# Attention scores computed in four row groups of TensorE, with work moved about the step to the second layer and unread matmuls placed in six waits

## The chip, the cores and the metric

The kernel runs on one core of one Trainium2 chip. The metric is the device time of one execution in microseconds (us); of several executions the median is taken.

## The reference, cut to what matters

x has 2 rows of 2048 tokens with 128 features. There are two layers, each followed by residual adds and layer norms.

- Layer 0, attention: `phi(x Wq)`, `phi(x Wk)` with `phi = elu + 1`, and `x Wv`, for 16 heads of 8 features. Per chunk of 128 tokens and per head, `A = (q k^T) * tril`, `num = A v + q S`, `den = sum(A) + q z`, `out = num / den`, and then S and z grow by the chunk's `k^T v` and `sum k`. Then `out Wo + bo`, the residual and a layer norm give x1.
- Layer 0, feed-forward: x1 is rounded to int8 with **one scale for the whole tensor**, `max|x1| / 127`, multiplied with int8 weights, scaled back, plus a bias; residual and layer norm give x2.
- Layer 1, recurrence: four gates f, i, o, z of x2; `c = f c + i z` along the tokens; `h = o tanh(layernorm(c))`; residual and layer norm give x3.
- Layer 1, feed-forward: two of 8 experts per token plus a shared expert, 176 and 352 hidden units; residual and layer norm.

## The kernel before, in words

One program; each engine has its own instruction list, written out by hand, and the lists meet at semaphores. The tokens are cut into 8 tiles of 512 (NT = 8), a tile into 4 chunks of 128 (SUB = 4, NC = 32 chunks). There are three stages:

1. **Attention** (`attn_tile` on each engine). For chunk c, PE turns the sums of chunk c-1 (`sums_turned`, L1564), multiplies q by the running state (`from_state`, L1539), multiplies the masked scores by v (`attend`, L1550, 16 fp32 matmuls, which are 32 instructions, into two column groups of 64), adds the first half's keys (`from_first_half`, L1545), and then works ahead: the scores of chunk c+1 (`score`, L1506), the output transposed and projected for chunk c-1 (`attn_transposed`, L1571, `out_project`, L1576), keys times values of chunk c+1 (`key_values`, L1521). In chunks 0 to 3 of a tile it also makes V, Q, K and the turned K of the next tile, and turns x of the tile after (`project_v`, `project_q`, `project_k`, `k_transposed`, `x_transposed`, L1474 to L1504).
   The scores of all 16 heads come from full-height matmuls: `q_quad` holds q four times, each copy with zeros outside its 32 features (ACT, `quads_apart`, L494; zeroed by POOL, L771), and `k_heads` holds k with zeros outside a head (two products on DVE, L1022, two on POOL, L802). Per half chunk there are two matmuls of 256 and 128 columns into one bank, then one mask product on DVE (`mask`, L1035, 128x384). The two halves of a chunk are apart on PE: the first ahead of `attn_transposed`, the second after the projections.
   DVE's order in a chunk is `normalise` (L1060), the q or k feature map, `add_state`, mask, `keep_values` (L1042), mask, `residual` (L1076) of the chunk before; ACT copies the sums and the turned output, and in between prepares the next tile's values (`own_values`, L481, 16 copies a tile); POOL splits the feed-forward weights, adds `bo`, makes its part of `k_heads` and the low part of x.
   In chunk 0, PE also turns the gate weights, the int8 weights and three rows of biases (`weights_turned`, `rows_spread`, L1459 to L1472) and waits for ACT's copies of them (L1611 to L1616).
2. **The step to the second layer.** At the end of attention DVE finds the largest |x1| (`last_largest`, L1104, `largest`, L1117, L1176 to L1188), PE turning it once (L1692). `ramp` (L238) is a list written out by hand that takes tiles 0 and 1 through int8 feed-forward, gates, recurrence and norms (`recur`, `quantise`, `emit`, with step numbers) until tile 0 can start the last feed-forward. POOL adds the feed-forward bias to x1 (`recur` step 0, L898) and takes the rounding constant off again (`quantise` step 9, L917).
3. **The expert feed-forward** (`moe_tile`), with recurrence work of later tiles between the blocks; `up` (L1736) makes the two products of a block, three matmuls of 512 columns each.

Waits stand in the lists: an engine does nothing behind a wait until it is met. PSUM has 8 banks; before, scores take banks 0 and 1, V and K bank 2, the turned output and its projection bank 3, x, Q and turned K bank 5.

Of the kernel before, what the change touches and what calls it, by code (L numbers as in the profile page):

```python
# [12 lines left out]
P = 128  # L13
# [9 lines left out]
def build_program(nc, x_in, Wq, Wk, Wv, Wo, bo, W8, w8_scale, ffn_bias, Wgates, gate_bias,  # L23
# [34 lines left out]
    with ExitStack() as ctx:  # L58
# [12 lines left out]
        SCORES = QUADS * (HALF + 32)  # L71
# [6 lines left out]
        ones_row = sb("ones_row", [1, P])  # L78
        minus_half = sb("minus_half", [P, SUB])
# [20 lines left out]
        x1_b = sb("x1_b", [P, SUB, E])  # L100
# [28 lines left out]
        q_quad = [sb1(f"q_quad{p}", [P, QUADS, TILE]) for p in range(2)]  # L129

        scores = [sb1(f"scores{h}", [P, SCORES]) for h in range(2)]
        causal = scores[0][:, 0:HALF]
# [75 lines left out]
        pb = [bank(f"bank{n}", [P, 512]) for n in range(8)]  # L208
        ps_scores = pb[0:2]
        ps_xqt = pb[5]  # L210
        ps_vk = pb[2]
# [3 lines left out]
        ps_attnT = pb[3][:, 0:P]  # L215
        ps_wo = pb[3][:, P:2 * P]
# [17 lines left out]

        def x1T_bank(t):
            return pb[7] if t < 3 else pb[6]

        def ramp(recur, emit, begin, quantise=None):  # L238
# [4 lines left out]
            def rounded(t, *steps):  # L243
                for step in steps:
                    if quantise:
                        quantise(t, step)

            def first(*steps):
                for step in steps:
                    recur(0, step)  # L250

            def second(*steps):
                for step in steps:
                    recur(1, step)

# [31 lines left out]
            out(15, 16, 17)  # L287
            second(20, 21, 22)
# [14 lines left out]
            "q_ready k_ps expk_ready expk_min k_ready v_ps v_ready ktok_ps ktok_ready kfirst_zero kheads_v kheads_p "  # L303
# [22 lines left out]
        def state_slot(c):  # L326

            return 2 if starts_row(c) else c % 2

# [97 lines left out]
        def _(act):  # L427
            def weights_out(b):

                act.wait_ge(s["w_tr"], b + 1)  # L430
                nc.scalar.activation(wT[:, 4 * b:4 * b + 4, :], pb[(0, 3)[b]][:].rearrange("p (n c) -> p n c", n=4),
                                     ACT.Copy).then_inc(s["w_tr_copied"], 1)

            def rows_out():

                act.wait_ge(s["w_tr"], 3)
                act.wait_ge(s["rows_bc_ps"], 1)
                nc.scalar.activation(w8T[:], pb[7][:, 0:P], ACT.Copy).then_inc(s["w8T_ready"], 1)
                nc.scalar.activation(rows_bc[:], pb[7][:, P:4 * P].rearrange("p (n c) -> p n c", c=P), ACT.Copy)\
                  .then_inc(s["rows_bc_ready"], 1)  # L440

            def front_x(t):
# [3 lines left out]
                nc.scalar.activation(xT[:], ps_xqt[:], ACT.Copy).then_inc(s["xT_ready"], 1)  # L446
                act.wait_ge(s["k_ps"], t)
                nc.scalar.activation(xT_hi[:], ps_xqt[:], ACT.Copy).then_inc(s["xThi_ready"], 1)  # L448

            def front_v(t, p):  # L450
                act.wait_ge(s["v_ps"], t + 1)
                if t > 1:
# [4 lines left out]
                                     ps_vk[:].rearrange("p (n d) -> p n d", d=D), ACT.Copy)\  # L457
                  .then_inc(s["v_ready"], 1)

            def front_q(t):  # L460
                act.wait_ge(s["q_ps"], t + 1)
                act.wait_ge(s["q_ready"], t)
                nc.scalar.activation(exp_q[:], ps_xqt[:], ACT.Exp).then_inc(s["expq_ready"], 1)

            def front_k(t):
                act.wait_ge(s["k_ps"], t + 1)
                act.wait_ge(s["k_ready"], t)
                nc.scalar.activation(exp_k[:], ps_vk[:], ACT.Exp).then_inc(s["expk_ready"], 1)

            def front_ktok(t, p):  # L470
# [5 lines left out]
                nc.scalar.activation(k_tok[p][:].rearrange("p s d -> p (s d)"), ps_xqt[:], ACT.Copy)\  # L476
                  .then_inc(s["ktok_ready"], 1)
                nc.scalar.activation(k_first[p][0:HALF].rearrange("p s d -> p (s d)"), ps_xqt[0:HALF, :], ACT.Copy)\
# [14 lines left out]

            def quads_apart(t, p):  # L494
                act.wait_ge(s["q_ready"], t + 1)
                if t > 1:
                    act.wait_ge(s["score_ps"], 2 * SUB * (t - 1))
                else:
                    act.wait_ge(s["quad_zero"], p + 1)
                for g in range(QUADS):  # L500
                    rows32 = slice(32 * g, 32 * g + 32)
# [1342 lines left out]
```

## Time and profile before

| | us |
|---|---|
| runs | 557.93, 559.96, 560.76; median 559.96 |
| the profiled execution, its own time | 560.35 |
| its span, first to last instruction | 558.5 |
| PE busy | 490.5 (88%) |
| PE weight loads busy | 400.4 (72%) |
| DVE busy | 408.4 (73%) |
| ACT busy | 343.4 (61%) |
| POOL busy | 301.1 (54%) |

The profile is of one execution. A busy PE counts matmuls that overlap as one stretch. The granted clock is a share of TensorE's full clock: 1.00 is 2.4 GHz and 0.50 is 1.2 GHz.

### The profile page before, as it was taken

Reading aid. Unit: us, or ns where it says so; the run is one execution under the profiler, and the core shown is the slowest. Engines: PE = TensorE matmul, PEld = TensorE weight load, DVE = VectorE, ACT = ScalarE, POOL = GpSimd, SP = SyncE. Lnnn points to the kernel's source line nnn. Section 1 sums busy time; section 2 is a strip of 40 time slices with the busy share of each in tenths; the row PEclk is TensorE's granted clock in tenths of the full one; section 3 lists DMA queues with packets and bytes.
Section 4 is the critical chain, followed back from the end, with each engine's and each line's share of the span. In section 5 each row is a group of like instructions: output and inputs, shape, how many; then the busy total and the mean of one; then the engine's idle time right before and its main releaser. Section 6 shows DMA issues by size and latency. Waiting matters only on the chain.

```text
span 558.5 us, 11291 instructions
## 1 busy us (share of the span) xinstructions
PE 490.5 (88%) x3468; PEld 400.4 (72%) x3468; DVE 408.4 (73%) x1148; ACT 343.4 (61%) x740; POOL 301.1 (54%) x403
## 2 busy tenths in 40 slices
PE   4789999999999435779999999999999999999993
PEld 3669989999999323557776767777777767777771
DVE  2446877887788776459678878977877887888672
ACT  3756877877783104355766666667667657756552
POOL 6741552652553223157576667677576676567561
PEclk9779999999999757589999999999999999999996
DMA  5510000000000000000000000000000000000001
GB/s 152 128 39 3 20 3 21 22 7 15 2 2 3 1 0 1 1 0 2 0 2 1 20 1 2 21 0 1 20 2 1 20 1 2 19 1 19 2 0 38
DMA packets 15056, 8.27 MB, mean 15 GB/s; under 512 B 1587, under 2 KB 14998, under 8 KB 14998
## 3 DMA queue, kind: packets, MB, share of 16 engines
q1 hardware_dynamic: 14998, 7.56, 5.1%
q8 instruction: 28, 0.46, 0.3%
q14 instruction: 30, 0.25, 0.1%
HBM read 5.46 MB, written 2.10 MB: 14 GB/s over the span
## 4 chain that ended last, share of the span: by engine, by line
PE 48%; ACT 13%; issue 13%; DVE 12%; POOL 11%; POOLq 1%; DMA 0%; SPq 0%; ACTq 0%; DVEq 0%
PE bank L1455 7%; PE bank L1457 7%; PE bank L1451 7%; PE bank L1456 7%; PE bank L1515 6%; POOL hid_lo L934 5%; PE bank L1533 5%; PE bank L1558 4%; POOL rstd L889 3%; ACT x L570 3%; ACT v_own L490 2%; ACT hid_hi L667 2%; PE bank L1527 2%; DVE cell L1252 2%; PE bank L1485 2%
## 5 line engine op out<-in xcount | busy, mean ns | idle before, releaser
L934 POOL TENSOR_TENSOR hid_lo<-hid,hid_hi 128x512 fp32r<-128x512 f32 (+1 forms) x111 | 143.6, 1294 | 101.3 <-ACT hid_hi L667 97.9
L1455 PE MATMUL bank<-x3T_hi,w_hi 128*128 128x512 f32 (+1 forms) x224 | 94.5, 422 | 0.0
L1457 PE MATMUL bank<-x3T_hi,w_lo 128*128 128x512 f32 (+1 forms) x224 | 89.3, 399 | 0.0
L1456 PE MATMUL bank<-x3T_lo,w_hi 128*128 128x512 f32 (+1 forms) x224 | 89.3, 398 | 0.0
L1374 DVE TENSOR_TENSOR gu<-bank,w_bc 128x512 f32<-128x512 f32 x88 | 60.6, 689 | 34.2 <-PE bank L1457 32.2
L1378 DVE TENSOR_TENSOR hid<-gu,bank 128x512 f32<-128x512 f32 x88 | 60.5, 688 | 21.7 <-ACT bank L656 19.2
L656 ACT ACTIVATE bank<-bank 128x512 f32<-128x512 f32 x88 | 51.8, 589 | 35.5 <-PE bank L1457 35.4
L667 ACT ACTIVATE hid_hi<-hid 128x512 fp32r<-128x512 f32 (+1 forms) x112 | 69.9, 624 | 4.6 <-DVE hid L1382 4.2
L1515 PE MATMUL bank<-q_quad,k_heads 128*128 128x256 f32 (+1 forms) x256 | 55.2, 341 | 1.8 <-POOL k_heads L802 1.8
L1039 DVE TENSOR_TENSOR scores<-bank,causal_half 128x384 f32<-128x384 f32 x64 | 35.4, 555 | 24.3 <-PE bank L1515 22.4
L1515 PEld LDWEIGHTS bank<-q_quad,k_heads 128*128 128x128 f32 x256 | 46.2, 197 | 7.0 <-issue 2.2
L1457 PEld LDWEIGHTS bank<-x3T_hi,w_lo 128*128 128x128 f32 (+1 forms) x224 | 42.2, 188 | 10.8
L1456 PEld LDWEIGHTS bank<-x3T_lo,w_hi 128*128 128x128 f32 (+1 forms) x224 | 42.4, 189 | 7.7
L1455 PEld LDWEIGHTS bank<-x3T_hi,w_hi 128*128 128x128 f32 (+1 forms) x224 | 42.3, 189 | 7.7
L1455 PE MATMUL bank<-hid_hi,w_hi 128*128 128x512 f32 (+1 forms) x112 | 45.2, 403 | 1.8 <-POOL hid_lo L934 1.8
L1457 PE MATMUL bank<-hid_hi,w_lo 128*128 128x512 f32 (+1 forms) x112 | 44.7, 399 | 0.0
L1456 PE MATMUL bank<-hid_lo,w_hi 128*128 128x512 f32 (+1 forms) x112 | 44.6, 398 | 0.0
L490 ACT ACTIVATE v_own<-v_tok 32x128 f32<-32x128 f32 x128 | 40.5, 317 | 3.0
L889 POOL TENSOR_TENSOR rstd<-var_eps,minus_half 128x4 f32<-128x4 f32 x28 | 30.9, 1105 | 4.1
L1558 PE MATMUL bank<-scores,v_own 128*36 128x64 f32 (+1 forms) x1024 | 31.3, 213 | 1.8 <-ACT v_own L490 1.8
L1558 PEld LDWEIGHTS bank<-scores,v_own 128*36 128x36 f32 x1024 | 27.1, 117 | 7.2 <-ACT v_own L490 2.7
L766 POOL TENSOR_TENSOR xT_lo<-xT,xT_hi 128x512 fp32r<-128x512 f32 x8 | 10.2, 1273 | 33.2 <-ACT xT_hi L448 33.2
(206 smaller groups left out, 1091.4 us busy)
## 6 DMA issues: line engine op xcount, KB each, us to landing
x_cur<-in_L_attn_x_dram SPq DMA_DIRECT2D x8, 256.0 KB, 2.8
out_dram<-x SPq DMA_DIRECT2D x8, 256.0 KB, 2.3
w_ff<-in_L_ffn_W_dram SPq DMA_DIRECT2D x2, 704.0 KB, 5.8
w_ff<-in_L_ffn_W_dram SPq DMA_DIRECT2D x8, 88.0 KB, 4.8
w_ff<-in_L_ffn_Ws_dram SPq DMA_DIRECT2D x2, 176.0 KB, 6.3
w_nat<-in_L_attn_W_dram SPq DMA_DIRECT2D x1, 256.0 KB, 3.3
w_raw<-in_L_ffn_weight_int_dram SPq DMA_DIRECT2D x1, 128.0 KB, 4.2
w_ff<-in_L_ffn_Ws_dram SPq DMA_DIRECT2D x1, 128.0 KB, 4.6
```

The source lines that it names most:

```text
L490: nc.scalar.activation(v_own[p][32 * r:32 * r + 32, :, QUADS * b:QUADS * (b + 1), r, 0:D], v_tok[p][32 * b:32 * b + 32, :, r::4, 0:D], ACT ...
L656: nc.scalar.activation(ps_g[j % 3][:], ps_g[j % 3][:], ACT.Silu).then_inc(s["silu_ready"], 1)
L667: nc.scalar.activation(hid_hi[b][0:m], hid[b][0:m], ACT.Copy).then_inc(s["hi_ready"], 1)
L889: nc.gpsimd.tensor_tensor(rstd[k][:], var_eps[k][:], minus_half[:], ALU.pow).then_inc(rs_r[k], 1)
L934: nc.gpsimd.tensor_tensor(hid_lo[b][0:m], hid[b][0:m], hid_hi[b][0:m].bitcast(F32), ALU.subtract)\
L1374: nc.vector.tensor_tensor(gu[j % 2][:], ps_u[j % 2][:], w_bc[p][:], ALU.mult)\
L1378: nc.vector.tensor_tensor(hid[b][:], gu[j % 2][:], ps_g[j % 3][:], ALU.mult)\
L1455: nc.tensor.matmul(o, w1, x_hi, start=first, stop=False)
L1456: nc.tensor.matmul(o, w1, x_lo, start=False, stop=False)
L1457: return nc.tensor.matmul(o, w0, x_hi, start=False, stop=last)
L1515: ins = nc.tensor.matmul(ps_scores[h][:, at:at + QUADS * size], k_heads[p][:, 4 * n + b, :, :].rearrange("p r j -> p (r j)"), q_quad[p][:, ...
L1558: ins = nc.tensor.matmul(ps_numT[rows, end - size:end], v_own[p][:, n, QUADS * b + g, :, :].rearrange("p r d -> p (r d)"), scores[h][:, at ...
```

## The change

- **Scores.** `q_quad` and ACT's copies into it are gone. Each of the four 32-feature row groups of PE multiplies its own 32 rows of `k_heads` with its 32 rows of `qT`, into a bank of its own (banks 0 to 3): per chunk 16 matmuls of 64 or 32 columns, both halves together. One mask product (128x768) takes the place of two; `keep_values` moves behind `residual`. All four `k_heads` products are POOL's.
- **Banks.** x, V, Q, K and turned K of all tiles but the first share one bank (`ps_proj`), so each projection waits until the one before has been read. The turned output and its projection move to bank 7, beside the turned sums: `sums_turned` waits for `yattn_ready` in place of `attn_ready`. `attn_transposed` moves ahead of the scores, `out_project` directly behind them.
- **Chunk 0.** The bias rows are spread before the first scores; the gate weights and the int8 weights are turned in chunks 29 and 30.
- **The largest value.** The last tiles' `last_largest` and `largest` come between `normalise` and `residual` of the last chunk; `largest` of the others moves to the next tile's first chunk. The bias add to x1 of tiles 0 and 1 moves into POOL's last two attention tiles (`x1_b` has two buffers).
- **Ramp.** Taking off MAGIC is ACT's for tiles 1 and 2; the first `up` stands ahead of tile 1's o gate; `keep_busy` issues 31 matmuls of 512 columns, whose results nobody reads, in six places.

```diff
-        SCORES = QUADS * (HALF + 32)
+        SCORES = 2 * (HALF + 32)
+        banks = bank("bank0to3", [P, 4 * 512])
+        ps_scores = banks[:].rearrange("p (g c) -> p g c", g=QUADS)[:, :, 0:SCORES]
+        ps_proj = pb[5]
+        ps_attnT = pb[7][:, 256:256 + P]
+        ps_wo = pb[7][:, 384:384 + P]
...
+        FILL = {("amax", 7): 3, ("x1 0", 7): 4, ("x1 1", 7): 10, (1, 2): 3, (0, 21): 3, (1, 12): 8}
...
             out(15, 16, 17)
+            up_first()
             second(20, 21, 22)
...
+        def bank_v(t):
+            return pb[6] if t == 0 else ps_proj
+        def bank_k(t):
+            return pb[4] if t == 0 else ps_proj
+        def spans(h):
+            return (2 * h, SCORES // 2 * h, HALF), (2 * h + 1, SCORES // 2 * h + HALF, 32)
...
                     if n == 0 and more:
                         own_values(t + 1, 1 - p, 0)
-                        own_values(t + 1, 1 - p, 1)
                     if n == 1 and more:
                         front_k(t + 1)
-                        quads_apart(t + 1, 1 - p)
+                        own_values(t + 1, 1 - p, 1)
-                    if c == 0:
+                    if c == NC - 3:
                         weights_out(1)
-                        rows_out()
+                    if c == NC - 2:
+                        w8_out()
...
+            def quantise(t, step):
+                if step == 9 and t in (1, 2):
+                    act.wait_ge(s["xs_ready"], t + 1)
+                    act.wait_ge(s["q8_ps"], t)
+                    nc.scalar.activation(xqT[:], xs[:], ACT.Identity, bias=minus_magic[:]).then_inc(s["xqT_ready"], 1)
...
-                for r in (2, 3):
+                for r in range(4):
                     nc.gpsimd.tensor_scalar(k_heads[p][:, :, r, :], ...
...
+            def add_bias(t):
+                if t > 1:
+                    pool.wait_ge(s["yffn_ready"], t - 1)
+                else:
+                    pool.wait_ge(s["x1_ready"], SUB * (t + 1))
+                nc.gpsimd.tensor_tensor(x1_b[t % 2][:], x1_all[:, SUB * t:SUB * (t + 1), :], ...
...
                 if t + 2 < NT:
                     x_low(t + 2)
+                else:
+                    add_bias(t + 2 - NT)
...
+            def mask(c):
+                dve.wait_ge(s["score_ps"], c + 1)
                 if c > 0:
+                    dve.wait_ge(s["attn_num_ps"], 2 * c)
+                nc.vector.tensor_tensor(scores[:], ps_scores, causal_half[:].unsqueeze(1).to_broadcast([P, QUADS, SCORES]),
+                                        ALU.mult).then_inc(s["masked"], 1)
...
                         add_state(c)
-                        mask(c + 1, 0)
-                        keep_values(c + 1)
-                        mask(c + 1, 1)
+                        mask(c + 1)
...
                         residual(t - 1, 1 - p, SUB - 1)
+                    if more:
+                        keep_values(c + 1)
+                    if n == 0 and t > 0:
                         attn_spread(t - 1)
-                    if n == 2 and t + 1 < NT:
-                        front_heads(t + 1, 1 - p)
-                    if n == 3 and t > 0:
-                        largest(t - 1)
-                    if c == 0:
+                    if n == 0 and t > 1:
+                        largest(t - 2)
+                    if c == NC - 4:
+                        w8_cast()
+                    if c == NC - 2:
                         split_turned(1)
...
             normalise(NC - 1)
+            last_largest(SUB - 2)
+            largest(NT - 2)
             residual(NT - 1, 1, SUB - 1)
-            last_largest(SUB - 2)
             last_norm(SUB - 1)
             last_largest(SUB - 1)
...
+            def score(c, n, p, t):
+                if n == 0:
+                    pe.wait_ge(s["kheads_p"], 4 * (t + 1))
+                    pe.wait_ge(s["q_ready"], t + 1)
+                pe.wait_ge(s["masked"], c)
+                for h in range(2):
+                    end = CHUNK * n + HALF * (h + 1)
+                    for b, at, span in spans(h):
+                        for g in range(QUADS):
+                            rows = slice(32 * g, 32 * g + 32)
+                            ins = nc.tensor.matmul(ps_scores[:, g, at:at + span],
+                                                   k_heads[p][rows, 4 * n + b, :, :].rearrange("p r j -> p (r j)"),
+                                                   qT[p][rows, end - span:end], start=True, stop=True)
                 ins.then_inc(s["score_ps"], 1)
...
             def sums_turned(c):
                 pe.wait_ge(s["numT_ready"], c + 1)
-                pe.wait_ge(s["attn_ready"], c)
+                pe.wait_ge(s["yattn_ready"], c)
...
                     from_first_half(c, n, p)
+                    if c > 0:
+                        attn_transposed(c - 1)
                     if n == 0 and t + 1 < NT:
                         project_v(t + 1)
                     if n == 3 and t + 2 < NT:
                         x_transposed(t + 2, p)
                     if more:
-                        score(c + 1, nn, np_, nt, 0)
+                        score(c + 1, nn, np_, nt)
                     if c > 0:
-                        attn_transposed(c - 1)
+                        out_project(c - 1)
                     if more:
                         key_values(c + 1, nn, np_, nt)
...
+            def keep_busy(t, step):
+                for _ in range(FILL.get((t, step), 0)):
+                    nc.tensor.matmul(pb[2 if t in ("amax", "x1 0") else 3][:], wT_hi[:, 0, :], w_hi[:, 0:TILE],
+                                     start=True, stop=True)
```

## Rows read from the trace of the kernel before

**Rows 1.** Busy time by stretch: PE, PEld, DVE, ACT, POOL (instructions); granted clock; DMA
```profile
72.00:92.00 20.00, 19.76 (x252) 18.26 (x250) 15.84 (x51) 15.58 (x39) 8.62 (x14) 1.00 0.05 16
...
189.00:213.00 24.00, 10.91 (x36) 7.66 (x36) 14.72 (x47) 3.53 (x6) 6.66 (x9) 0.50 0.00 0
...
219.80:240.20 20.40, 16.27 (x47) 11.93 (x48) 10.07 (x34) 7.12 (x11) 1.91 (x3) 0.50 0.00 1
```

**Rows 2.** Timeline of PE, chunks 0 to 2: start, us, engine, line, what [idle before]
```profile
28.35 0.71 PE L1451 MATMUL bank<-ident,w_nat 128*128 128x128 f32 x5
...
32.60 0.57 PE L1451 MATMUL bank<-ident,numT 100*128 100x100 f32 x2 [2.71 <-ACT w8T L438]
...
33.95 1.55 PE L1558 MATMUL bank<-scores,v_own 128*36 128x64 f32 x32
...
41.08 0.92 PE L1558 MATMUL bank<-scores,v_own 128*36 128x64 f32 x32
```

**Rows 3.** Timeline of PE, last chunk of a tile in the steady attention
```profile
105.95 0.92 PE L1558 MATMUL bank<-scores,v_own 128*36 128x64 f32 x32
106.80 0.56 PE L1533 MATMUL bank<-qT,kv_own 128*100 128x64 f32 x4
107.20 0.61 PE L1451 MATMUL bank<-ident,x_cur 128*128 128x128 f32 x4
107.64 0.82 PE L1515 MATMUL bank<-q_quad,k_heads 128*128 128x256 f32 x4
108.30 0.27 PE L1451 MATMUL bank<-ident,attn 128*128 128x128 f32 x1
...
108.90 0.81 PE L1515 MATMUL bank<-q_quad,k_heads 128*128 128x256 f32 x4
109.55 0.39 PE L1578 MATMUL bank<-wT,attnT 128*128 128x128 f32 x2
...
109.95 0.60 PE L1533 MATMUL bank<-qT,state 128*100 128x128 f32 x4
110.48 0.56 PE L1558 MATMUL bank<-scores,v_own 128*36 128x64 f32 x16
```

**Rows 4.** Timeline of DVE in the same chunk
```profile
109.75 0.56 DVE L1039 TENSOR_TENSOR scores<-bank,causal_half 128x384 f32<-128x384 f32 x1
110.22 0.28 DVE L1082 TENSOR_TENSOR y_attn<-bank,x_bo 128x128 f32<-128x128 f32 x1
```

**Rows 5.** Timeline of PE's weight loads, router of the expert stage
```profile
509.63 0.19 PEld L1723 LDWEIGHTS bank<-w_router,x3T_lo 128*128 128x128 f32 x1
509.74 0.19 PEld L1721 LDWEIGHTS bank<-w_router,x3T_hi 128*128 128x128 f32 x1
```

**Rows 6.** Timeline of DVE and POOL after the last chunk
```profile
190.81 0.29 DVE L1082 TENSOR_TENSOR y_attn<-bank,x_bo 128x128 f32<-128x128 f32 x1 [1.73 <-PE bank L1578]
...
193.06 1.26 POOL L898 TENSOR_TENSOR x_b<-x_all,rows_bc 128x512 f32<-128x512 f32 x1
193.13 1.21 DVE L1108 SCALAR_TENSOR_TENSOR last_shift<-last_mv,last_rstd 128x1 f32<-128x1 f32 x1 [0.66 <-POOL last_rstd L871]
...
195.07 0.16 DVE L1177 TENSOR_REDUCE amax<-amax 128x1 f32<-128x11 f32 x1
```

**Rows 7.** Timeline of PE, x2 of tile 0 in the ramp
```profile
205.31 1.12 PE L1451 MATMUL bank<-ident,x 128*128 128x128 f32 x4 [5.81 <-DVE x L1213]
```

**Rows 8.** The chain that ended last, in the ramp: start, us, what
```profile
202.62 1.22 DVE shift L1209
...
207.96 0.80 PE bank L1455
208.75 0.43 PE bank L1456
...
210.93 0.70 ACT tanh_i L599
...
212.98 0.71 DVE iz L1244
```

More of the change, by code:

```diff
@@ L128, in build_program @@
         v_own = [sb1(f"v_own{p}", [P, SUB, 4 * QUADS, 4, DV]) for p in range(2)]
-        q_quad = [sb1(f"q_quad{p}", [P, QUADS, TILE]) for p in range(2)]
-        scores = [sb1(f"scores{h}", [P, SCORES]) for h in range(2)]
-        causal = scores[0][:, 0:HALF]
+        scores = sb1("scores", [P, QUADS, SCORES])
         state = sb1("state", [P, 3, QUADS, 64])
@@ L205, in build_program @@
         x4 = sb("x4", [P, SUB, E])
[L208 to L211, printed above, removed]
+        banks = bank("bank0to3", [P, 4 * 512])
+        pb = [banks[:, 512 * n:512 * (n + 1)] for n in range(4)] + [bank(f"bank{n}", [P, 512]) for n in range(4, 8)]
+        ps_scores = banks[:].rearrange("p (g c) -> p g c", g=QUADS)[:, :, 0:SCORES]
+        ps_proj = pb[5]
         ps_numT = pb[6][:, 0:2 * CHUNK]
@@ L246, in rounded @@
                         quantise(t, step)
+                        behind(f"x1 {t}", step)
             def first(*steps):
@@ L250, in first @@
                     recur(0, step)
+                    behind(0, step)
             def second(*steps):
@@ L254, in second @@
                     recur(1, step)
+                    behind(1, step)
             def out(*steps):
@@ L492, in own_values @@
                                          ACT.Copy).then_inc(s["vown_ready"], 1)
[L494 to L501, printed above, removed]
-                    nc.scalar.activation(q_quad[p][rows32, g, :], qT[p][rows32, :], ACT.Copy).then_inc(s["qquad_ready"], 1)
             def chunk_turned(c):
@@ L912, in quantise @@
             def quantise(t, step):
-                if step == 9 and t:
+                if step == 9 and t > 2:
                     pool.wait_ge(s["xs_ready"], t + 1)
@@ L1161, in _ @@
             keep_values(0)
-            for h in range(2):
-                mask(0, h)
-            dve.wait_ge(s["wl_int8"], 16)
-            nc.vector.tensor_copy(w_nat[:, 8, :], w8_raw[:, :, 0]).then_inc(s["w8_cast"], 1)
+            mask(0)
             for i in range(PAIRS):
@@ L1625, in _ @@
             k_transposed(0, 0)
+            rows_spread()
+            pe.wait_ge(s["rows_bc_ready"], 1)
             pe.wait_ge(s["state_zero"], 5)
-            for h in range(2):
-                score(0, 0, 0, 0, h)
+            score(0, 0, 0, 0)
             key_values(0, 0, 0, 0)
```

164 lines of the change are left out of this document (72 added, 92 removed).

## The prediction, made before the change was run

> **What bounds the kernel now.** I read the busy times by stretch first. In the attention PE works 19.76 us of every 20.0 us, at the full clock (granted 1.00, which is 2.4 GHz), beside 15.8 on DVE and 15.6 on ACT [rows 1]: PE is the bound there. From 189 to 213 us and from 219.8 to 240.2 us, the step to the second layer, the clock is granted at 0.50 (1.2 GHz), and PE is busy for 10.91 of 24.00 us in the first of these: there the chain through DVE, ACT, POOL and PE decides, and PE's links in it run at half speed [rows 1]. The expert stage, over half of the span, is not touched; what is won ahead of it comes off the end, since its own order and work stay.
>
> The timeline of PE then shows two things. Chunk 0 costs 4.25 us between 28.35 and 32.60 us, for turned weights and a wait on ACT's copies; and chunk 1, at the low clock behind that idle time, reaches the next `attend` only 7.13 us after its own [rows 2]. In the steady state, slot by slot (start to next start), a chunk is `attend` 0.85, `from_first_half` 0.40, scores 0.66 and 0.65, `attn_transposed` with `key_values` 0.60, `out_project` with `sums_turned` 0.40, `from_state` 0.53: 4.09 us, and four of them leave 3.7 us of a 20.1 us tile for the next tiles' projections and turns, of which one set of four is 0.44 [rows 3]. So the scores are 1.31 us of a chunk, 42 us in all.
>
> **The change part by part.** All times are set against the profiled execution's own 560.35 us (its span is 558.5); the median of the runs, 559.96, lies 0.39 below.
>
> *Scores.* 4 matmuls, 8 instructions of 256 and 128 columns, together 1536 columns, become 16 matmuls, 32 instructions of 64 and 32 columns. Added up their columns are the same 1536; a gain comes only where the row groups run side by side. No row shows row groups. The nearest is `attend`: 32 instructions of the same 64 and 32 columns in column groups, 0.85 us [rows 3]. Going into it costs 0.09 more: the four instructions of `from_state` ahead of it take 0.53, where the four that turn x, of the same 128 columns, take 0.44 [rows 3]. I take 0.95 us, a gain of 0.36 a chunk. Lower end: four groups wholly side by side, 1.31 / 4 = 0.33, and 0.1 at either side, 0.53. Upper end: the loads. A 128-column weight load with hardly any columns behind it comes every 0.11 us (router, 8 and 16 columns) [rows 5], and 32 such in a row would be 3.5 us, 3.75 with the sides.
>
> *What it turns into.* `sums_turned` now waits for the residual of two chunks back, and that stands on DVE behind the merged mask. A mask of 384 columns takes 0.56 and a product of 128 takes 0.28, so 768 columns take about 0.98; the mask starts 0.20 after the scores' slot ends, and residual starts 0.09 before the mask's end [rows 4]. So `sums_turned` can start 0.20 + 0.98 - 0.09 + 0.28 + 0.05 = 1.42 us after the scores. PE has `out_project` and `key_values` behind them, 0.71 us (0.60 less 0.11 for one transpose, plus 0.22). In the chunks that then project Q or K the rest is covered; with the turned K (as long as the turned x, 0.44) 0.27 us stays open, in a tile's last chunk all of 0.71. That is 0.98 us a tile lost again, and behind this wait stand all of PE's later instructions, DVE's `normalise` with them. Four gains of 0.36 less 0.98 is 0.46; I take 0.4 a tile, since DVE also comes later to the attention output, which now has to be turned ahead of the scores. Over 6.5 tiles -2.6; in the last tile no projection covers the wait, three chunks at +0.27 more: **-1.8 us**.
>
> *What lies beside other work.* ACT's four copies into `q_quad`, DVE's two head products and one fixed mask cost are off the path already (15.6 and 15.8 of 20 us [rows 1]), and count for nothing but slack. POOL's two more head products lie in its idle time, 8.6 of 20 us busy [rows 1]; uncovered they would hold the first scores of a tile by 1.5 us each. The shared bank makes V, Q, K follow ACT's reads; each has a chunk or a score slot in between. No DMA moves.
>
> *Chunk 0.* The 4.25 us go; the weights are turned in chunks 29 and 30, in the open wait above, for nothing. Chunk 1 should take a chunk with a K projection, 4.09 + 0.75, in place of 7.13: -2.3; its first part, at the low clock from 32.60 to 33.95, gives 0.65 more [rows 2]. Together **-7.2 us**. It rests on POOL and ACT not being late at the start themselves; then half of it stays.
>
> *The end of attention.* Between the last residual (190.81) and the reduced maximum (195.07) lie `last_largest` of the third chunk and of the fourth. The third's moves into the 1.73 us for which DVE waits for the last projection. Its size I read from the fourth's: 195.07 - 193.13 is 1.94, of which 1.05 is `last_shift` running beside POOL's bias add, so 0.85. The bias add is gone from there, so those 1.05 go as well [rows 6]. Against that DVE splits the gate weights late, in chunk 30, ahead of `normalise`: +0.2 net. **-1.7 us**.
>
> *The ramp.* The same contention ends for tile 1's bias add: `shift` took 1.22 [rows 8], -1.05. The rest hangs on the clock. An unread matmul of 512 columns is 0.43 us at the low level [rows 8]; the 23 in the first stretch are 9.9 us, half of that at the full one, and that stretch has 13.1 us of idle PE [rows 1], 5.81 of them in the one wait that gets ten [rows 7]. So they fit, at either level, and I take their direct cost as nothing (uncovered: the three ahead of the f gate, 0.2 to 0.6 us). If they keep the clock at 1.00 from tile 0's x2 on, four sets of four transposes go from 1.12 [rows 7] to 0.6 (as the turned x, [rows 3]): -1.9. The gates of tile 0: from 207.96 to 212.98 PE makes three gates in turn; at the full clock the first is ready in about 0.95, and then three tanh of 0.70 on ACT decide, 3.05 in place of 5.02 [rows 8]: -1.95. Of what is left in the second stretch (16.27 us of PE at the low level, so at most 8.1 to win [rows 1]) DVE and ACT keep most: the o gate of tile 1 now stands behind the first `up`, its tanh ahead of the first silu, and DVE's routing behind that. I take -1.5, between 0 and -4. Together -6.4.
>
> Sum: -1.8 - 7.2 - 1.7 - 6.4 = -17.1, from 560.35 to 543.25; with the 0.39 to the median, **543 us**.
>
> **A rule against the scores.** The rows let the load of 128 weight columns take 0.11 us whatever follows it; whether a load of 32 rows is cheaper, and whether four groups load at once, they leave open. The Trainium skill, "TensorE: Matmul & The Clock Gate", LDWEIGHTS (loading the stationary operand), says that the time goes by the columns alone, so that 32 rows of 128 columns cost what 128 rows cost; no row here shows a 32-row load. By that rule alone, one load after another, the sum would be that of the first rival below. "TensorEngine Tiling (Array Packing)", Key Properties, has different tiles load and multiply in parallel; `attend` agrees so far that 32 loads and matmuls fit into 0.85 us.
>
> **The rivals.**
> - *Weight loads decide; slower.* Place: the 32 loads of a chunk's scores. If the two loads of one matmul hold up the next group's, 16 x 0.11 + 0.2 = 1.98 us: 29 chunks x (1.98 - 0.95) = +30, 573 us; one after another, 3.75: +81, 624 us. It decides from about 0.043 us a load ((0.95 + 17.1 / 29 - 0.2) / 32). For it: these loads have 128 columns, `attend`'s have 36 [rows 3]. Against: in `attend` loads of two groups evidently run beside each other. Chance 0.09.
> - *Row groups wholly side by side.* Scores 0.53: 29 x -0.42 = -12, of which ACT's and DVE's latency keep some: 532 us. For it: four banks, four groups, no shared operand. Chance 0.24.
> - *The unread matmuls do not hold the clock.* Then only the 1.05 of the ramp stays, and the o gate behind the first `up` costs some: 549 us. For it: with PE busy 10.91 of 24.00 us the clock stayed at 0.50 all through the first stretch [rows 1], and the unread matmuls do not fill all of the rest. Chance 0.13.
> - *The start is not freed:* POOL's four head products and ACT's 16 value copies are late in place of the copies of chunk 0; half of the 7.2 stays: 547 us. Chance 0.08.
>
> **How the numbers follow.** The forecast has 0.44, with 538 to 548 of its own (the route part, 0 to -4, and 0.1 us on the scores' slot, which is 3 us). 0.02 is left for a sum that cancels. The range takes in all but the first rival: from 529 (side by side, with the whole of the route part) to 553 (clock not held and scores at 1.1 us). A measurement of this kernel can tell about 0.5%, 2.8 us, from no change. Faster 0.88 (all but the first rival and most of the 0.02, less some of the clock's case with slower scores), same 0.03, slower 0.09.
>
> **What would show it.** A steady attention tile of 19.7 us with scores in slots of about 0.95, and PE idle ahead of the turned sums, released by DVE's residual, in two chunks of four: right. The same slot at 0.5 or over 1.5: the second or the first rival. `attend` of chunks 1 and 2 about 5 us apart, with no wait on ACT in chunk 0. The granted clock at 1.00 through most of the stretch from x2 of tile 0 on, transposes of 0.6 there, and tanh of three gates back to back. It is wrong if PE still fills a tile, if a projection waits for the shared bank, or if the expert stage's length changes.

## The result, and the profile after

The changed kernel takes 551.52 us in the median of four runs (550.89 to 553.21), the kernel before 559.25 (557.93 to 560.76): a ratio of 0.987, 95% interval 0.983 to 0.990. It is faster, by 7.7 us or 1.3%, where 17 were forecast. The two profiled executions lie further apart than the medians: 550.89 against 560.35 us of own time, 548.1 against 558.5 in span. The account by stages below is that of the two spans, 10.4 us.

Busy time by stretch of the changed kernel (columns as in [rows 1]): the clock is at 0.80 to 0.87, where the kernel before has 0.50, 0.57 and 0.60 in the same three windows. It is neither held nor lost.

```profile
190.00:200.00 10.00, 6.46 (x33) 4.84 (x31) 6.93 (x23) 1.32 (x2) 1.02 (x1) 0.84 0.00 1
200.00:215.00 15.00, 11.32 (x50) 8.67 (x49) 10.41 (x33) 8.08 (x14) 5.01 (x7) 0.87 0.01 2
215.00:240.00 25.00, 17.33 (x68) 12.48 (x67) 13.60 (x50) 10.78 (x20) 7.44 (x9) 0.80 0.00 0
```

The timeline of PE of the changed kernel: `attend` (L1579) of chunks 0 and 2, the last two chunks of a tile in the steady attention, `attend` of chunk 31, then two places of the ramp.

```profile
22.65 1.10 PE L1579 MATMUL bank<-scores,v_own 128*36 128x64 f32 x32
...
32.84 0.92 PE L1579 MATMUL bank<-scores,v_own 128*36 128x64 f32 x32
...
94.97 0.28 PE L1464 MATMUL bank<-ident,attn 128*128 128x128 f32 x1
95.18 1.09 PE L1537 MATMUL bank0to<-qT,k_heads 32*128 32x64 f32 x32
96.20 0.49 PE L1598 MATMUL bank<-wT,attnT 128*128 128x128 f32 x2
96.53 0.41 PE L1548 MATMUL bank<-v_tok,k_first 128*128 128x144 f32 x2
...
97.02 0.60 PE L1464 MATMUL bank<-ident,kT 128*128 128x128 f32 x4
97.80 0.36 PE L1464 MATMUL bank<-ident,numT 100*128 100x100 f32 x2 [0.18 <-DVE y_attn L1097]
...
101.45 0.49 PE L1598 MATMUL bank<-wT,attnT 128*128 128x128 f32 x2
...
102.02 0.41 PE L1548 MATMUL bank<-v_tok,k_tok 128*128 128x144 f32 x2
102.89 0.36 PE L1464 MATMUL bank<-ident,numT 100*128 100x100 f32 x2 [0.46 <-DVE y_attn L1097]
...
179.53 0.92 PE L1579 MATMUL bank<-scores,v_own 128*36 128x64 f32 x32
...
207.97 3.40 PE L1663 MATMUL bank0to<-w_hi,wT_hi 128*128 128x512 f32 x8
211.21 0.60 PE L1464 MATMUL bank<-ident,c_norm 128*128 128x128 f32 x4
...
221.18 0.77 PE L1468 MATMUL bank0to<-x3T_hi,w_hi 128*128 128x512 f32 x1 [1.57 <-DVE x3T_lo L1317]
...
223.88 0.63 PE L1468 MATMUL bank<-x2T_hi,wT_hi 128*128 128x512 f32 x1
```

Against [rows 3] three things have changed. The scores (L1537) are one slot of 1.02 us in place of 0.66 and 0.65, but the turned output ahead of them now takes 0.21 to the next start (0.11 before) and the projection behind them 0.33 (0.22). And the turned sums start late, with the residual (`y_attn`) as the releaser. They start at 97.80, where the turned K, 0.44 long, would let them start at 97.46; and at 102.89, where the keys times values, 0.25 from 102.02, would let them start at 102.27.

DVE and ACT of the changed kernel, timeline: the merged mask with the residual behind it, the reduced maximum, two of the gates and their product, x3 of tile 0, and the o gate of tile 1.

```profile
101.59 0.96 DVE L1054 TENSOR_TENSOR scores<-bank0to,causal_half 128x768 f32<-128x768 f32 x1 [2.13 <-PE bank0to L1537]
102.46 0.28 DVE L1097 TENSOR_TENSOR y_attn<-bank,x_bo 128x128 f32<-128x128 f32 x1
...
188.94 0.17 DVE L1190 TENSOR_REDUCE amax<-amax 128x1 f32<-128x11 f32 x1
...
201.36 0.69 ACT L602 ACTIVATE tanh_f<-bank,gate_bh 128x512 f32<-128x512 f32 x1 [0.60 <-PE bank L1470]
202.06 0.70 ACT L607 ACTIVATE tanh_i<-bank0to,gate_bh 128x512 f32<-128x512 f32 x1
...
203.53 0.69 DVE L1257 SCALAR_TENSOR_TENSOR iz<-tanh_i,tanh_z 128x512 f32<-128x512 f32 x1 [0.90 <-ACT tanh_i L607]
...
219.64 0.60 ACT L649 ACTIVATE x3T_hi<-bank 128x512 fp32r<-128x512 f32 x1 [3.43 <-PE bank L1464]
...
225.05 0.69 ACT L617 ACTIVATE tanh_o<-bank,gate_bh 128x512 f32<-128x512 f32 x1 [4.23 <-PE bank L1470]
```

Of the kernel before, three rows of the timeline that answer to these and have not stood yet:

```profile
183.23 0.92 PE L1558 MATMUL bank<-scores,v_own 128*36 128x64 f32 x32
...
230.14 0.60 ACT L635 ACTIVATE x3T_hi<-bank 128x512 fp32r<-128x512 f32 x1 [3.30 <-PE bank L1451]
...
233.11 0.69 ACT L609 ACTIVATE tanh_o<-bank,gate_bh 128x512 f32<-128x512 f32 x1 [1.80 <-PE bank L1457]
```

So the lead of the changed kernel over the one before, milestone by milestone (start before less start after), with the term of the sum for the stretch up to it:

| up to | lead, us | gained in the stretch | forecast |
|---|---|---|---|
| `attend` of chunk 2, 41.08 against 32.84 | 8.2 | 8.2 | 7.2 |
| `attend` of chunk 31, 183.23 against 179.53 | 3.7 | -4.5 | 1.8 |
| reduced maximum, 195.07 against 188.94 | 6.1 | 2.4 | 1.7 |
| x3 of tile 0, 230.14 against 219.64 | 10.5 | 4.4 | 4.9 |
| x3 of tile 1, 268.44 against 258.64 | 9.8 | -0.7 | 1.5 |
| end of the span | 10.4 | 0.6 | 0 |

The 4.9 is the 6.4 forecast for the ramp without the 1.5 of the routing. No part of the change touches the very end. The 0.6 there goes with the clock: it falls to 0.50 11.0 us before the end in the one execution and 6.2 before it in the other, at 547.47 and 541.89. No run tests that by itself.

### The profile page after: what moved, and what is told of

The parts are those of the page before. It is cut to its first block, busy times and chain, and to the rows that moved or that the text cites. A ratio compares the mean times of both kernels' runs of the same rounds, so it can differ in the third digit from the quotient of the medians.

```text
span 548.1 us, 12741 instructions
## 1 busy us (share of the span) xinstructions
PE 490.1 (89%) x4267; PEld 394.0 (72%) x4267; DVE 396.3 (72%) x1102; ACT 323.1 (59%) x710; POOL 306.6 (56%) x416
## 3 DMA queue, kind: packets, MB, share of 16 engines
HBM read 5.46 MB, written 2.10 MB: 14 GB/s over the span
## 4 chain that ended last, share of the span: by engine, by line
PE 48%; DVE 18%; issue 13%; POOL 10%; ACT 9%; POOLq 1%; DVEq 0%; DMA 0%; SPq 0%; ACTq 0%
PE bank L1464 7%; PE bank0to L1537 5%; POOL hid_lo L956 4%; PE bank L1554 4%; PE bank0to L1468 4%; PE bank L1468 4%; PE bank L1579 4%; PE bank0to L1470 4%; PE bank L1470 4%; PE bank L1469 4%; PE bank0to L1469 4%; ACT x L578 3%; POOL rstd L915 3%; ACT hid_hi L681 2%; DVE cell L1265 2%
## 5 line engine op out<-in xcount | busy, mean ns | idle before, releaser
L1387 DVE TENSOR_TENSOR gu<-bank0to,w_bc 128x512 f32<-128x512 f32 x88 | 60.7, 689 | 36.1 <-PE bank0to L1470 34.3
L1468 PE MATMUL bank0to<-x3T_hi,w_hi 128*128 128x512 f32 (+1 forms) x192 | 79.6, 415 | 1.6 <-DVE x3T_lo L1317 1.6
L1470 PE MATMUL bank0to<-x3T_hi,w_lo 128*128 128x512 f32 (+1 forms) x192 | 76.7, 400 | 0.0
L1469 PE MATMUL bank0to<-x3T_lo,w_hi 128*128 128x512 f32 (+1 forms) x192 | 76.7, 399 | 0.0
L1391 DVE TENSOR_TENSOR hid<-gu,bank0to 128x512 f32<-128x512 f32 x64 | 44.0, 688 | 19.1 <-ACT bank0to L670 17.4
L670 ACT ACTIVATE bank0to<-bank0to 128x512 f32<-128x512 f32 x64 | 37.6, 588 | 30.6 <-PE bank0to L1470 30.5
L1468 PEld LDWEIGHTS bank0to<-x3T_hi,w_hi 128*128 128x128 f32 (+1 forms) x192 | 36.4, 190 | 9.7 <-ACT x3T_hi L649 1.8
L1470 PEld LDWEIGHTS bank0to<-x3T_hi,w_lo 128*128 128x128 f32 (+1 forms) x192 | 36.4, 190 | 9.0
L1469 PEld LDWEIGHTS bank0to<-x3T_lo,w_hi 128*128 128x128 f32 (+1 forms) x192 | 36.5, 190 | 7.4
L1537 PE MATMUL bank0to<-qT,k_heads 32*128 32x64 f32 (+1 forms) x1024 | 35.8, 277 | 2.0 <-issue 2.0
L1537 PEld LDWEIGHTS bank0to<-qT,k_heads 32*128 32x128 f32 x1024 | 32.3, 190 | 6.6 <-issue 3.6
L1579 PE MATMUL bank<-scores,v_own 128*36 128x64 f32 (+1 forms) x1024 | 29.6, 211 | 0.0
L1579 PEld LDWEIGHTS bank<-scores,v_own 128*36 128x36 f32 x1024 | 26.0, 116 | 4.7 <-issue 0.3
```

What stands on the lines that cost most here:

```text
L1387: nc.vector.tensor_tensor(gu[j % 2][:], ps_u[j % 2][:], w_bc[p][:], ALU.mult)\
L1391: nc.vector.tensor_tensor(hid[b][:], gu[j % 2][:], ps_g[j % 3][:], ALU.mult)\
L1468: nc.tensor.matmul(o, w1, x_hi, start=first, stop=False)
L1469: nc.tensor.matmul(o, w1, x_lo, start=False, stop=False)
L1470: return nc.tensor.matmul(o, w0, x_hi, start=False, stop=last)
L1537: ins = nc.tensor.matmul(ps_scores[:, g, at:at + span], k_heads[p][rows, 4 * n + b, :, :].rearrange("p r j -> p (r j)"), qT[p][rows, end - ...
```

## The experiments

**Where the attention's 6.3 us went.** The attention was to gain 1.8 us and lost 4.5. Four kernels with one part changed each (the mask in halves here; chunk 0, the unread matmuls and the o gate below) were measured against the kernel before on one chip (its median there 558.86).

*The mask in halves.* The two halves of the scores are masked apart again, 128x384 each, with the residual between them (in the last tile, `last_largest` and `last_norm` go behind the second half too):

```diff
-                        mask(c + 1)
...
+                        mask(c + 1, 0)
                     if n > 0:
                         residual(t, p, n - 1)
...
+                    if more:
+                        mask(c + 1, 1)
```

> The changed kernel with its merged mask cut into two 128x384 products again, and the residual of the chunk before between them. Theory: in the changed kernel the turned sums wait in two chunks of four for the residual, which stands on DVE behind the 128x768 mask (0.34 us with the turned K, 0.62 in a tile's last chunk); with the residual ahead of the second half it starts about 0.4 us sooner, so the steady attention tile goes from 20.43 to about 19.7 us and the whole to about 546. Rival, the pace of attention is set by the scores' slot and its sides alone: the tile stays within 0.1 of 20.43 and the time at 551, or rises by the 0.1 us that a second mask product costs on DVE.

Measured: 547.04 us, ratio 0.978 (0.975 to 0.981), 4.5 us less than the changed kernel. A steady tile (`attend` of chunk 13 to chunk 17) takes 19.73 us in place of 20.43. Its timeline, last chunk of a tile:

```profile
118.14 1.09 PE L1544 MATMUL bank0to<-qT,k_heads 32*128 32x64 f32 x32
119.17 0.49 PE L1605 MATMUL bank<-wT,attnT 128*128 128x128 f32 x2
...
119.74 0.41 PE L1555 MATMUL bank<-v_tok,k_tok 128*128 128x144 f32 x2
120.20 0.36 PE L1471 MATMUL bank<-ident,numT 100*128 100x100 f32 x2
```

The turned sums start 1.03 us after the scores' slot ends, not 1.44; behind the turned K the wait is gone. So the wait for the residual behind the mask is shown as a cost of some 0.7 us a tile.

*What sets the scores' pace.* Three probes issue the 16 score matmuls of a chunk a second time, over the same places: as they are, with half of the moving columns, and with half of the weight columns. Each was run once: 580.50, 581.16 and 568.68 us.

```diff
-                for h in range(2):
+                for i, h in ((0, 0), (0, 1), (1, 0), (1, 1)):
...
+                            size, m = (span // 2, P) if i else (span, P)
```

(In the third, `(span, P // 2)`; in the first no sizes are changed.)

> The measure for the two probes before it: all 16 score matmuls a second time as they are. It adds 1.03 us less what one slot holds of a change of shape at its sides: 0.85 to 1.03. The gap ahead of the first and behind the last (0.1 us each) comes once a chunk, as without the second pass.

> A probe of the scores' slot: the changed kernel issues the 16 score matmuls of a chunk a second time, with half of each one's moving columns (32 and 16 in place of 64 and 32), over the same places, so that nothing changes in what is computed. One slot takes 1.03 us. If columns set the pace, the second pass adds 0.5; if loads of 128 weight columns or the count of instructions do, it adds 1.0.

> The same probe, but the second pass has all moving columns and loads only half of the weight columns (64 in place of 128), so that it writes again the first 64 rows of the scores. If the loads set the pace, it adds about 0.5 us; if columns or the count of instructions do, 1.0.

Timeline of PE, scores and the next start, in the probe with the whole second pass,

```profile
98.24 1.99 PE L1537 MATMUL bank0to<-qT,k_heads 32*128 32x64 f32 x64
100.16 0.49 PE L1598 MATMUL bank<-wT,attnT 128*128 128x128 f32 x2
```

in the one with half of the moving columns,

```profile
98.57 1.97 PE L1538 MATMUL bank0to<-qT,k_heads 32*128 32x64 f32 x64
100.48 0.49 PE L1599 MATMUL bank<-wT,attnT 128*128 128x128 f32 x2
```

and in the one with half of the weight columns:

```profile
99.50 1.69 PE L1538 MATMUL bank0to<-qT,k_heads 32*128 32x64 f32 x64
101.12 0.49 PE L1599 MATMUL bank<-wT,attnT 128*128 128x128 f32 x2
```

The slots are 1.92, 1.91 and 1.62 us, so the second pass adds 0.89, 0.88 and 0.59 to 1.03. Half of the columns takes off 0.01, half of the weights 0.30: the loads set the pace, at 0.89 / 32 = 0.028 us each, a quarter of the 0.11 of a load by itself [rows 5].

A quarter could mean that a load of 32 rows is four times as short, or that four loads run side by side. The timeline of PE's weight loads in the changed kernel, two windows of 0.01 us (from 95.38 and from 95.49), tells which:

```profile
95.29 0.20 PEld L1537 LDWEIGHTS bank0to<-qT,k_heads 32*128 32x128 f32 x4
...
95.39 0.21 PEld L1537 LDWEIGHTS bank0to<-qT,k_heads 32*128 32x128 f32 x4
```

Four loads begin within 0.02 us, and the next four 0.11 later, eight such rounds from 95.18 to 95.95. One load of 32 rows lasts 0.187 us in the median, about as long as the 0.19 of 128 rows [rows 5]. So four loads run side by side.

In the last probe the loads of 64 columns come in fours every 0.057 us (100.52 to 100.92 for eight rounds), half of 0.11. The rest of its 0.59 is one gap: 0.25 us lie between the last round of 128 columns (100.27) and the first of 64, 0.14 more than between two rounds. The same 0.25 lies between the last round of the scores in the changed kernel (95.95) and the next full-height load (96.20). So a change of shape costs 0.14 us at both of these places, and a block of scores costs its neighbours 0.10 ahead and 0.11 behind.

*The order of the groups.* The two inner loops of the scores exchanged, so that a group's two matmuls follow each other:

> The changed kernel with the two inner loops of the scores exchanged: the two matmuls (four instructions) of a row group come one behind the other, where before neighbours in the list are of different groups. If neighbours of different groups load and multiply side by side, the slot grows from 1.03 us to 1.3 (32 instructions of 48 columns in the mean at 0.83 ns a column, as in the full-height scores) or to over 2 (loads of 0.11 us on one group uncovered half of the time). If the pace is the count of instructions, it stays at 1.03.

One run, 551.29 us; the slot is 1.06 (96.06 to 97.12), close to the forecast for the count of instructions. The probe with half of the weight columns rules that out as the pace: as many instructions, 0.30 less. So the order of the list costs 0.03 and hardly matters. The loads still begin in fours, within 0.04 us, every 0.11 us. That PE takes the loads of other groups ahead of its list would explain it; no run shows it.

**Chunk 0 alone.** In the kernel before, only the bias rows go ahead of the first scores and the two sets of weights to chunks 29 and 30:

```diff
-                    if c == 0:
+                    if c == NC - 3:
                         weights_turned(1)
-                        rows_spread()
-                        pe.wait_ge(s["w_tr_copied"], 2)
-                        pe.wait_ge(s["w8T_ready"], 1)
-                        pe.wait_ge(s["rows_bc_ready"], 1)
+                    if c == NC - 2:
+                        w8_turned()
...
-                    if c == 0:
+                    if c == NC - 2:
                         split_turned(1)
```

> The kernel before with one part of the change alone: the bias rows spread ahead of the first scores, the gate weights and the int8 weights turned in chunks 29 and 30. Theory, the whole lead of 8.2 us that the changed kernel has at the third chunk comes from this: the third chunk's product with the values starts at about 33.5 us in place of 41.08, and the time is 551.5 to 552.5, since the last tile's chunks have no room and give some 0.5 us back. Rival, half of it comes from the products of q that are gone and from POOL's two zeroings less: 36 to 38 us at that point, 554 to 556.

Measured: 555.59 us, ratio 0.993 (0.990 to 0.995). Timeline of PE and DVE: `attend` of chunks 0 and 2, and the end of attention.

```profile
24.61 0.92 PE L1565 MATMUL bank<-scores,v_own 128*36 128x64 f32 x32
...
34.84 0.92 PE L1565 MATMUL bank<-scores,v_own 128*36 128x64 f32 x32
...
178.83 0.42 DVE L987 CAST wT_hi<-wT 128x512 fp32r<-128x512 f32 x1
179.28 0.69 DVE L989 TENSOR_TENSOR wT_lo<-wT,wT_hi 128x512 fp32r<-128x512 f32 x1
179.89 0.17 DVE L1069 TENSOR_SCALAR den<-bank 128x16 f32<-128x16 f32 x1
```

The start lies between the two theories, the time in the rival's range. The move gives 6.2 us at chunk 2; the other 2.0 of the 8.2 come with the rest of the change (`attend` of chunk 0 is at 22.65 in the changed kernel, 24.61 here). Its scores start at 17.79 in place of 19.18, without ACT's 2.58 us of copies into `q_quad` ahead of them; that these are the 2.0 is a reading of the trace, not tested by itself. And 1.7 of the 6.2 are given back: 0.5 up to chunk 31 (177.49), where PE turns the weights, and 1.2 from there to the reduced maximum (190.56), where the split of the gate weights, 1.1 us, stands on DVE ahead of `normalise`, on the path.

**The ramp.** *No unread matmuls:* `FILL = {}`.

> The changed kernel without its 31 unread matmuls. Theory, they hold the clock for the first gates and the turns and cost 0.6 us where eight of them overrun the normed cell: three gates of tile 0 take 5.0 us again in place of 3.15, and the turns of the normed cell, the cell's output and x3 about 1.1 us each in place of 0.65; 0.6 comes back; 553.5 to 555. Rival, the clock would be granted without them, since attention ends earlier and tile 1's bias add is gone: 551, with the gates still 3.1 us.

Measured: 553.59 us, ratio 0.989 (0.986 to 0.993). From the reduced maximum to x3 of tile 1 it takes 71.9 us, the changed kernel 69.7: the 31 matmuls are worth 2.2. Timeline of ACT without them:

```profile
203.35 0.69 ACT L602 ACTIVATE tanh_f<-bank,gate_bh 128x512 f32<-128x512 f32 x1 [1.11 <-PE bank L1470]
204.63 0.69 ACT L607 ACTIVATE tanh_i<-bank0to,gate_bh 128x512 f32<-128x512 f32 x1 [0.59 <-PE bank0to L1470]
```

The tanh are 1.28 apart and wait for PE; in the changed kernel they stand back to back, 0.70 apart. But from the cell (204.26) to tanh of the turned, normed cell (211.85) the changed kernel takes 7.59 us and this one 7.32: the eight matmuls from 207.97, at the low clock, end 0.8 us after the normed cell.

*The o gate ahead of the products again:* `up_first()` behind `second(20, 21, 22)`.

> The changed kernel with tile 1's o gate back ahead of the first block's two products. Theory: the o gate behind six matmuls at the low clock makes ACT's tanh, the table load behind it and the first silu late (the lead over the kernel before falls from 10.5 us at the split x3 to 8.1 at the first silu); with the order of before the first silu starts about 1.5 us sooner, and 1 to 1.5 us of it lasts to the end: 550. Rival, the routing chain waits for the logits and its own ten steps, not for the silu: within 0.5 us of 551.5. Third, the products first is a gain that other losses hide: 553.

Measured: 549.98 us, ratio 0.984 (0.981 to 0.987). Timeline of ACT, x3 of tile 0 and the o gate:

```profile
219.91 0.60 ACT L649 ACTIVATE x3T_hi<-bank 128x512 fp32r<-128x512 f32 x1 [3.43 <-PE bank L1464]
...
222.78 0.69 ACT L617 ACTIVATE tanh_o<-bank,gate_bh 128x512 f32<-128x512 f32 x1 [1.69 <-PE bank L1470]
```

From x3 to the tanh of the o gate 2.87 us, in the changed kernel 5.41. x3 of tile 1 comes at 256.60, 2.0 us sooner, while x3 of tile 0 was 0.3 later. The time is 1.5 us less, which the intervals of the two ratios, 0.983 to 0.990 and 0.981 to 0.987, would not settle. The trace shows the gain up to x3 of tile 1; of the 2.0 there, 0.9 is left at the end of the span (547.2 against 548.1).

**Put together.** *First try.* The mask in halves, the o gate first, the gate weights turned in chunks 27 and 28, and the largest value of an earlier tile taken in a tile's last chunk, not its first:

> The changed kernel with the mask in halves around the residual, tile 1's o gate ahead of the first block's products, the gate weights and int8 weights turned in chunks 27 and 28 (in place of 29 and 30; DVE splits them in chunk 28, ahead of no last value), and the largest value of an earlier tile taken in a tile's last chunk in place of its first. Theory: the parts add up, 547.0 less 1.5 for the o gate, less 1 to 1.5 for the weights (they made chunk 30 1 us longer and stood ahead of normalise), less about 0.25 a tile where the largest value made the next chunk's attention output late: 541 to 543. Rival, the weights cost the same in any chunk, since PE and DVE are full there: 545.

Measured: 546.54 us, ratio 0.977 (0.975 to 0.980), no less than the mask alone. The first chunk of a tile grew from 5.60 to 6.08 and the second fell from 5.00 to 4.70; the last three chunks take 4.54, 5.47 and 5.05 in place of 4.26, 5.31 and 4.28. Timeline of DVE and PE, chunk 29:

```profile
166.05 0.39 DVE L1005 CAST wT_hi<-wT 128x512 fp32r<-128x512 f32 x1
166.48 0.69 DVE L1007 TENSOR_TENSOR wT_lo<-wT,wT_hi 128x512 fp32r<-128x512 f32 x1
...
167.58 0.29 DVE L1089 TENSOR_TENSOR attn<-bank,rden 128x128 f32<-128x128 f32 x1
...
167.93 0.33 PE L1471 MATMUL bank<-ident,attn 128*128 128x128 f32 x1 [1.00 <-DVE attn L1089]
```

Both pieces still stand between a mask and the next `normalise`; they hold whichever chunk they are put in.

*More unread matmuls.* The same with 100 in 15 waits (the lines that issue them in the new places are left out):

```diff
-        FILL = {("amax", 7): 3, ("x1 0", 7): 4, ("x1 1", 7): 10, (1, 2): 3, (0, 21): 3, (1, 12): 8}
+        FILL = {("end", 0): 2, ("end", 1): 3, ("end", 2): 1, ("amax", 7): 7, ("x1 0", 7): 9, ("x1 1", 7): 20, (1, 2): 4, (0, 21): 9,
+                ("x1 2", 7): 3, (1, 12): 10, (1, 15): 5, (1, 17): 3, (1, 19): 6, ("out", 15): 5, ("up", 2): 13}
```

> The same with 100 unread matmuls in 15 waits in place of 31 in six, each place filled for the full clock (0.23 us each), among them the waits at the end of attention, ahead of x3 and ahead of the routing weights' turn. Theory, PE's idle time is what lowers the clock: no stretch at 0.50 from the end of attention to the expert stage, and what PE does on the chain there is halved: 2 to 3 us less than the one beside it. Rival: the fills at a low clock take twice the time and overrun their waits, so they cost what they win or more: the same within 1 us, or slower.

Measured: 542.13 us, ratio 0.969 (0.967 to 0.972), 4.4 less than the one beside it. Busy time by stretch:

```profile
176.00:186.00 10.00, 7.83 (x68) 5.38 (x67) 7.97 (x33) 1.70 (x5) 1.66 (x3) 1.00 0.01 2
186.00:200.00 14.00, 13.08 (x66) 10.02 (x66) 10.14 (x36) 4.27 (x7) 2.15 (x5) 1.00 0.00 1
200.00:215.00 15.00, 14.02 (x69) 10.03 (x68) 10.35 (x35) 5.91 (x11) 4.63 (x5) 1.00 0.00 1
215.00:230.00 15.00, 13.63 (x71) 10.71 (x70) 9.37 (x34) 8.87 (x17) 5.07 (x7) 1.00 0.00 1
```

The clock is granted in full through the end of attention and the whole ramp. x3 of tile 1 comes 2.9 us sooner (250.31 against 253.21); the other 1.4 of the two spans' 4.3 lie at the very end, where the clock falls 5.8 us before the end here and 11.7 before it there, which the change doesn't explain.

*DVE's gaps.* Then the largest value, the split of the gate weights and the last values move ahead of a mask, where DVE waits for the scores anyway, and `keep_values` ahead of the last tile's `last_norm` (left out here):

```diff
                     if more:
                         add_state(c)
+                    if t > 1 and n == (0 if t == NT - 1 else 3):
+                        largest(t - 2)
+                    if c == NC - 3:
+                        split_turned(1)
+                    if t == NT - 1 and n > 1:
+                        last_largest(n - 2)
+                    if more:
                         mask(c + 1, 0)
```

> The kernel with 100 unread matmuls, and four pieces of DVE's work moved into its idle time ahead of a mask (1.26 us in the last tile, where it waits for the scores), out of the stretch between a mask and the next normalise: the largest value of an earlier tile, the split of the gate weights (chunk 29), the last values; and the products of keys and values ahead of the last mean. Theory: what stands between a mask and the next normalise is on the path (normalise, turned output, scores, mask), what stands ahead of a mask is not; the first chunk of a tile goes from 6.08 back to 5.6 us, five times, chunk 30 from 5.46 to 4.7, and PE's wait of 0.57 for the products of keys and values goes: 3 to 4 us less than the kernel before it, 538.5. Rival, PE is full again as soon as one of these is gone: 1 us less at most, 541.

Measured: 539.51 us, ratio 0.964 (0.961 to 0.967): the fastest, 12 us less than the changed kernel. The reduced maximum comes at 182.65 in place of 186.01; the first chunk of a tile is back at 5.59 with the second at 4.70, chunk 30 takes 4.39 in place of 5.46. Chunk 31 took 5.89, where 5.18 was: not all of the last values fit.

## Why the prediction was right and wrong

The direction was right. The time lies inside the range, but the range takes in all rivals but one, so that says little. The size was wrong, 7.7 us in place of 17, and the largest miss is one step of the attention.

**The step that failed: "I take 0.95 us, a gain of 0.36 a chunk".** The slot is 1.03 and its sides 0.2 more, so 1.23 stands in place of 1.31 and the gain is 0.08 a chunk, 0.28 short, 8 us over 29 chunks. Two terms of the sum failed, and the smaller one hides a wrong mechanism. The 0.85 was taken from `attend`, of the same instruction count, with the loads held to be hidden; they are the pace, and it is 0.89. That the two figures lie so near is luck: `attend`'s loads have 36 columns, these 128. The larger term is the change of shape: 0.09 was counted, on one side, and it costs about 0.35, that is 0.10 ahead, 0.14 in the slot and 0.11 behind.

The rival "weight loads decide" had the mechanism right and the price wrong, 0.055 to 0.11 a load where 0.028 is measured, below the 0.043 (0.042 by its own sum) from which the change would have lost. "Wholly side by side" (0.53) assumed that columns decide; taking half of them away takes off 0.01.

The rules of the Trainium skill stand as follows. "TensorE: Matmul & The Clock Gate", LDWEIGHTS (loading the stationary operand), says that a load's time goes by its columns, however few its rows. The traces agree: 0.187 us for 32 rows and 0.19 for 128, and a round of loads every 0.057 us with 64 columns in place of 0.11 with 128. "TensorEngine Tiling (Array Packing)", Key Properties, says that different tiles load and multiply in parallel; the loads that begin in fours agree. Each by itself misled, one to 3.75 us and the other to 0.53; the two together give 32 x 0.11 / 4 = 0.88.

**The wait it turns into: right.** Forecast 0.98 a tile, measured 0.34 + 0.62 = 0.96, and the mask in halves takes 0.70 off the tile again. Missed beside it: a gain of 0.43, since `attend` of a tile's first chunk no longer waits between its halves for ACT's values (1.28 to 0.85), and a loss of 0.18, where the attention output is late for its turn ahead of the scores. Four times -0.08, and 0.96, 0.18 and -0.43, make +0.39; the tile is 0.33 longer, 20.43 against 20.10, where 0.4 shorter was forecast.

**Weights "for nothing" in chunks 29 and 30: wrong.** From `attend` of chunk 27 to that of chunk 31 the change loses 2.9 us (lead 6.6 to 3.7), 0.8 forecast. Not all of that is the weights: with the mask in halves and the weights in the same chunks, these four chunks take 18.10 us in place of 19.80, and 16.88 in the kernel before. So 1.7 go with the merged mask and 1.2 stay. In the kernel before, the same move alone costs 0.5 up to chunk 31. "+0.2 net" for DVE's split, which comes behind `attend` of chunk 31, was too little: it is 1.1 us ahead of the last `normalise` but one, on the path, and there the move alone loses 1.2 more.

**Chunk 0: the size nearly, the reason in part.** 8.2 against 7.2, of which 6.2 is the move and 2.0 the rest of the change, by the trace the scores' lighter start. "The start is not freed" fell.

**The end of attention and the ramp up to x3: right in the main.** 2.4 against 1.7 (though the split's 1.1 lies in it; what brought more is not shown) and 4.4 against 4.9. The shift's 1.05 came, and 1.87 of the gates' 1.95: from the f gate's first matmul (200.38) to the product of two gates 3.15 us in place of the 5.02 of [rows 8]. Of the turns, that of x2 still takes 1.12 as in [rows 7]: the ten unread matmuls end 2.6 us ahead of it, and the clock falls to 0.50 at 197.1 in that wait. Eight overran the normed cell. So unread work was too little in one place and too much in another. (Four times 1.12 less 0.6 is 2.1, not the 1.9 that the sum took.) "The clock is not held" was half true.

**The route: the wrong sign.** 1.5 forecast as a gain, 0.7 lost. The prediction named the o gate behind the first `up` and put it down as a cost that the faster clock would outweigh; but the clock fell to 0.50 just there, the six matmuls took 2.7 us (221.18 to 223.88), and ACT's tanh, table load and silu all stood behind them. With the o gate first again, x3 of tile 1 comes 2.0 us sooner.

The misses add up, in the terms of the table. The attention came 6.3 short, the route 2.2 and the ramp up to x3 0.5; chunk 0 came 1.0 better, the end of attention 0.7 and the very end 0.6. That is 6.7 in all, the 17.1 forecast less 10.4.

## What to carry to other kernels

With small matmuls in row groups, count the weight loads and divide by the groups; the moving columns may cost nothing, and a change of shape on both sides has its own price. When two results are put into one bank, look at what stands in the reading engine's queue ahead of the read: that, and not the read, is the new wait. Work on an engine that is not the bottleneck was free here only ahead of a wait that it had anyway, and unread matmuls paid when they filled a wait and no more, counted at the clock that they themselves bring.

## What was not expected of the hardware

With 64 weight columns in row groups, four loads with their matmuls come every 0.057 us, one in 0.014 us in the mean. The Trainium skill, "TensorE: Matmul & The Clock Gate", section "Wait — 56ns, not 53.3ns?", has starts no nearer than about 25 ns however small the matmul; for matmuls of different row groups the measurement decides, and they come nearer. And with PE's waits filled, the clock was granted at 1.00 from 25.5 us to 534 us of a span of 539.9, where the kernel before had it at 0.50 for the 44.4 us of two stretches of [rows 1].
